# Tile 0 of layer 2 in plain fp32, and a reordered start, in an eight-core CIN tower

**Trace summary.** The page is one execution under the profiler, slowest core; times in us unless marked ns, Lnnn a source line. Parts: engine busy times, 40 slices in busy tenths (PEclk is TensorE's granted clock), DMA queues, the critical chain, the costliest instruction groups (busy, mean ns, idle before and its releaser), DMA issues.

```text
span 112.4 us, 1961 instructions; the slowest of 8 cores (110.6 to 112.4 us)
## 1 busy us (share of the span) xinstructions
PE 106.6 (95%) x643; PEld 80.7 (72%) x643; DVE 70.3 (63%) x198; ACT 66.5 (59%) x213; POOL 70.6 (63%) x72
## 2 busy tenths in 40 slices
PE   4999997899899999999999999999999999999992
PEld 2334494577678888588878878778888787678890
DVE  1001477999536963594899769847896877954021
ACT  4030228975772459989544898775757998552030
POOL 1776247779999769989998795900966381760000
PEclk9999999999999999999999999999999999999999
DMA  3785799200000000000000004999960000000000
GB/s 35 161 245 133 186 248 303 91 4 8 3 6 3 6 3 1 2 0 9 5 0 4 1 4 94 299 334 290 246 208 7 0 0 0 0 6 0 6 0 0
DMA packets 3450, 8.29 MB, mean 74 GB/s; under 512 B 1151, under 2 KB 1976, under 8 KB 3312
## 3 DMA queue, kind: packets, MB, share of 16 engines
q1 hardware_dynamic: 2672, 7.98, 24.9%
q0 software_dynamic: 768, 0.18, 1.6%
HBM read 8.16 MB, written 0.00 MB: 73 GB/s over the span
## 4 chain that ended last, share of the span: by engine, by line
PE 83%; DVE 6%; ACT 5%; DMA 4%; issue 1%; DVEq 0%
PE group_ps L698 15%; PE group_ps L703 13%; PE group_ps L706 13%; PE x_ps L686 10%; PE x_ps L773 10%; ACT parts L452 4%; PE s_ps L725 4%; DMA e_sb<-in_tables,rows_sb 4%; DVE w_lo L513 3%; PE pair_ps L733 2%; PE pair_ps L652 2%; PE pair_ps L666 2%; PE turn_ps L676 2%; PE x_ps L733 2%; PE group_ps L754 2%; PE s_ps L666 1%
## 5 line engine op out<-in xcount | busy, mean ns | idle before, releaser
L452 ACT ACTIVATE parts<-group_ps,x0c 128x128 f32<-128x128 f32 x176 | 49.2, 395 | 19.6 <-PE group_ps L706 19.2
L565 DVE SCALAR_TENSOR_TENSOR parts<-group_ps,x0c,parts 128x128 f32<-128x128 f32 x136 | 37.6, 342 | 11.1 <-PE group_ps L706 8.3
L421 POOL TENSOR_TENSOR parts<-parts 128x512 f32<-128x512 f32 x25 | 32.2, 1289 | 16.0 <-ACT parts L452 14.9
L698 PE MATMUL group_ps<-w_hi,x_hi 128*128 128x512 f32 x80 | 36.4, 455 | 0.5 <-ACT x_hi L442 0.4
L703 PE MATMUL group_ps<-w_lo,x_hi 128*128 128x512 f32 x80 | 31.2, 390 | 0.5 <-DVE w_lo L513 0.4
L371 POOL DMA_INDIRECT e_sb<-in_tables,rows_sb x24 | 24.8, 1032 | 10.1 <-PE pair_ps L652 2.7
L706 PE MATMUL group_ps<-w_hi,x_lo 128*128 128x512 f32 x80 | 30.9, 386 | 0.0
L698 PEld LDWEIGHTS group_ps<-w_hi,x_hi 128*128 128x128 f32 x80 | 15.0, 188 | 5.8 <-ACT parts L452 1.2
L703 PEld LDWEIGHTS group_ps<-w_lo,x_hi 128*128 128x128 f32 x80 | 15.1, 189 | 3.5 <-DVE w_lo L513 1.2
L706 PEld LDWEIGHTS group_ps<-w_hi,x_lo 128*128 128x128 f32 x80 | 15.0, 188 | 3.0
L686 PE MATMUL x_ps<-z_sb,w_sb 117*128 117x256 f32 (+1 forms) x70 | 15.3, 341 | 0.0
(11 more groups left out here) (65 smaller groups left out, 83.7 us busy)
## 6 DMA issues: line engine op xcount, KB each, us to landing
w_raw<-in_w SPq DMA_DIRECT2D x1, 2496.0 KB
w_raw<-in_w SPq DMA_DIRECT2D x3, 512.0 KB, 5.5
wt_sb<-in_wt SPq DMA_DIRECT2D x1, 768.0 KB
w_raw<-in_w SPq DMA_DIRECT2D x2, 256.0 KB, 3.7
wt_sb<-in_wt SPq DMA_DIRECT2D x1, 512.0 KB
w_raw<-in_w SPq DMA_DIRECT2D x1, 448.0 KB
w_raw<-in_w0a SPq DMA_DIRECT2D x1, 409.5 KB
w_raw<-in_w0b SPq DMA_DIRECT2D x1, 409.5 KB
```

The lines of the kernel that those rows point to most:

```text
L421: nc.gpsimd.tensor_tensor(place(t, 1), place(t, 1), place(t, k), ALU.add).then_inc(pool_sum, 1)
L452: last = nc.scalar.activation(field(t, k, j), by_two(bank[:, j * MAPS:(j + 1) * MAPS]), ACT.Copy, scale=x0c[:, t, lo + j:lo + j + 1])
L565: nc.vector.scalar_tensor_tensor(out=field(t, None, j), in0=by_two(group_ps[n % 4][:, j * MAPS:(j + 1) * MAPS]), scalar=x0c[:, t, lo + j:l ...
L698: nc.tensor.matmul(to, x1_hi[:, cols], w_high, start=True, stop=False)
```

**Starting point.**

| what | value |
|---|---|
| median of 3 runs | 114.52 us (113.91 to 114.59) |
| the profiled execution's own time | 114.19 us |
| its span on the slowest core | 112.4 us (cores 110.6 to 112.4) |
| TensorE busy | 106.6 us (95%) |
| VectorE busy | 70.3 us (63%) |
| ScalarE busy | 66.5 us (59%) |
| GpSimd busy | 70.6 us (63%) |
| granted TensorE clock, every slice | 9 tenths or more |

**Reference program.**

```python
e = stack([tbl_f[ids[:, f]] for f in range(39)], axis=1)          # (512, 39, 16), fp32
x0 = xk = e
for W in (f0, f1, f2):                                            # 39*39 x 128, 128*39 x 128, 128*39 x 128
    z = einsum('bfd,bgd->bfgd', x0, xk).reshape(b, f * g, d)
    xk = einsum('bpd,pm->bmd', z, W); outs.append(xk)
z = sum(concatenate(outs, axis=1), axis=-1)                       # (512, 384)
h = maximum(concatenate([z, dense_ctx], axis=1) @ W_top1 + b_top1, 0)
y = maximum(h @ W_top2 + b_top2, 0) @ W_top3
```

**Modification.** All ten groups of tile 0 use one fp32 matmul each, of a plain copy of x1 (x1_raw) and of w1 as it lands; the split parts of w1 are first read in tile 1, and the steps that make them move to later places. The matmuls on zeros are seven, then one of 256 columns behind the landing of w0's second half, then the rows of x0. For chunk 0 VectorE splits x0 straight from the bank as soon as the rows are done, and ScalarE's copy of it comes behind the split. The columns of x0 (x0c) are made by one fp32r matmul per tile from the split x0, with 40 columns of a tile in PSUM in place of 39; chunk 0's stand behind layer 1. Places of other steps and two owner lists move by a few groups.

```diff
-OWNERS = ('AAVVAAVVAA', 'AAVVAVAVAA', 'AAAVAVAVAA', 'AAVVAVAVAV', 'AVAVAAVVAV', 'VAAVAAAVVA', 'AVVAAVAVAV',
+OWNERS = ('AAVVAAVVAA', 'AAVVAVAVAA', 'AAVAAVAVAA', 'AAVVAVAVAV', 'AVAVAAVVAV', 'VAAVAAAVAV', 'AVVAAVAVAV',
...
-HIGH_AT = {2: -1, 3: -1, 4: 2, 5: 3}
-LOW_AT = {2: -1, 3: 0, 4: 2}
-POOL_LOW_AT = {5: 1}
+IN_FP32 = 10
+HIGH_AT = {0: -2, 1: -2, 2: 0, 3: 1, 4: 3, 5: 5}
+LOW_AT = {0: -2, 1: -1, 2: 2, 3: 4, 4: 6}
+POOL_LOW_AT = {5: 6}
-ROWS_AT = {1: 1, 2: 9, 3: 27, 4: 49}
-SHIFT_AT = {1: (3, 3), 2: (12, 13, 13, 14), 3: (31, 31, 33, 34), 4: (51, 51, 54, 54)}
-COLS_AT = {1: 4, 2: 11, 3: 34, 4: 50}
-Z_AT = {1: (4, 6), 2: (12, 12, 13, 14), 3: (32, 33, 33, 33), 4: (50, 53, 53, 53)}
+ROWS_AT = {1: 0, 2: 9, 3: 27, 4: 49}
+SHIFT_AT = {1: (3, 5), 2: (12, 13, 13, 14), 3: (31, 31, 33, 34), 4: (51, 51, 54, 54)}
+COLS_AT = {1: 6, 2: 11, 3: 36, 4: 50}
+Z_AT = {1: (5, 6), 2: (12, 12, 13, 16), 3: (32, 33, 33, 33), 4: (50, 52, 52, 52)}
...
-WARM_UP = (9, 1, 0)
+WARM_UP = (7, 1)
...
             def copy_a(c):
+                if c == 0:
+                    act.wait_ge(x0_two_ready, 1)
                 act.wait_ge(a_done, c + 1)
...
+            def raw_x1():
+                act.wait_ge(x1_step, STEPS)
+                nc.scalar.activation(x1_raw[:, :], x1_ps[:, 0:TCOLS], ACT.Copy).then_inc(x1_raw_ready, 1)
...
             copy_a(0)
-            high_w1(0)
+            for p in HIGH_AT:
+                if HIGH_AT[p] == -2:
+                    high_w1(p)
+            raw_x1()
             copy_x0c(0)
-            high_w1(1)
             high_x1(0)
...
             def split_x0(c):
                 n = CHUNKS[c] * D
-                dve.wait_ge(a_ready, c + 1)
+                if c == 0:
+                    dve.wait_ge(a_done, 1)
+                else:
+                    dve.wait_ge(a_ready, c + 1)
                 nc.vector.tensor_copy(x0_hi[:, 0:n], pair_ps[0:2 * F0, 0:n]).then_inc(x0_hi_ready, 1)
...
             def columns_of_x0(c):
-                pe.wait_ge(a_ready, c + 1)
+                pe.wait_ge(x0_two_ready, c + 1)
...
-                    mm = nc.tensor.matmul(turn_ps[:, F0 * t:F0 * (t + 1)], a_sb[0:F0, TCOLS * t:TCOLS * (t + 1)], eye,
+                    mm = nc.tensor.matmul(turn_ps[:, (F0 + 1) * t:(F0 + 1) * (t + 1)], x0_two[:, TCOLS * t:TCOLS * (t + 1)], sel_b_sb[:, 0, 0:F0 + 1],
                                           start=True, stop=True)
...
-                if t == 0:
+                if t == 0 and g < IN_FP32:
+                    pe.wait_ge(w1_in[piece], 16)
+                    return nc.tensor.matmul(to, x1_raw[:, :], w1_raw[:, lo:hi, :].rearrange("g f m -> g (f m)"),
+                                            start=True, stop=True)
+                new = t == 0 or t == 1 and g < IN_FP32
+                if new:
                     pe.wait_ge(w1_hi_ready, piece + 1)
...
             pe.wait_ge(idle_ready, 1)
             warm_up(WARM_UP[0], x1_ps)
             pe.wait_ge(consts_in, 16)
+            pe.wait_ge(w0_in[1], 16)
+            warm_up(1, x1_ps, 256)
             rows_of_x0(0)
-            warm_up(WARM_UP[1], x1_ps)
+            warm_up(WARM_UP[1], x1_ps, 256)
             pe.wait_ge(sel_b_ready, 1)
             for i in range(len(PIECES[0])):
                 shift_x0(0, i, 0)
-            columns_of_x0(0)
-            warm_up(WARM_UP[2], x1_ps)
             pe.wait_ge(w0_ready, 1)
             for k in range(STEPS):
                 layer_1(0, k)
+            columns_of_x0(0)
```

More of the change, by code:

```diff
@@ L64 @@
 W1_PIECES = ((0, 4), (4, 8), (8, 16), (16, 24), (24, 32), (32, F0))
-HIGH_AT = {2: -1, 3: -1, 4: 2, 5: 3}
-LOW_AT = {2: -1, 3: 0, 4: 2}
-POOL_LOW_AT = {5: 1}
-ROWS_AT = {1: 1, 2: 9, 3: 27, 4: 49}
-SHIFT_AT = {1: (3, 3), 2: (12, 13, 13, 14), 3: (31, 31, 33, 34), 4: (51, 51, 54, 54)}
-COLS_AT = {1: 4, 2: 11, 3: 34, 4: 50}
-Z_AT = {1: (4, 6), 2: (12, 12, 13, 14), 3: (32, 33, 33, 33), 4: (50, 53, 53, 53)}
-L1_AT = {1: (7, 7, 7, 8, 8, 8, 8), 2: (13, 13, 14, 14, 15, 15, 17), 3: (33, 33, 34, 34, 35, 37, 37), 4: (52, 53, 54,
-         54, 55, 56, 57)}
+IN_FP32 = 10
[6 more added lines that the diff above has]
+Z_AT = {1: (5, 6), 2: (12, 12, 13, 16), 3: (32, 33, 33, 33), 4: (50, 52, 52, 52)}
+L1_AT = {1: (7, 7, 7, 8, 8, 8, 8), 2: (13, 13, 14, 15, 15, 15, 17), 3: (33, 33, 34, 34, 35, 37, 37), 4: (52, 53, 54,
+         54, 54, 55, 57)}
 LEFT = (0, 0, 0, 0, 0, 0, 0, 0)
-SUM_AT = (26, 34, 36, 45, 53, 66, 75, 80)
-S_AT = [28, 37, 41, 49, 60, 69, 78]
+SUM_AT = (26, 34, 35, 45, 53, 65, 75, 80)
+S_AT = [28, 37, 43, 49, 60, 69, 79]
 FIRST_GATHERS = 6
-GATHER_GROUP = (1, 1, 5, 7, 9, 11, 13, 15, 17, 25, 29, 32, 35, 38, 39)
-SUM_DELAY = (2, 0, 0, 0, 0, 0, 0, 0)
-DIAG_GROUP = (0, 9, 19, 29, 39, 45, 55, 61)
+GATHER_GROUP = (1, 1, 5, 7, 9, 11, 13, 15, 17, 25, 27, 32, 35, 38, 39)
+SUM_DELAY = (2, 0, 0, 0, 0, 1, 0, 0)
+DIAG_GROUP = (0, 8, 18, 28, 40, 44, 54, 62)
 HALF = BC // 2
@@ L229, in dlrm_tower @@
         w1_lo = sb("w1_lo", [128, F0, MAPS], f32r)
+        x1_raw = sb("x1_raw", [128, TCOLS])
         x1_hi = sb("x1_hi", [128, COLS], f32r)
@@ L255, in dlrm_tower @@
         sel_a = consts_sb[0:ROWS, SEL_A:EYE].rearrange("p (s r) -> p s r", s=3)
-        eye = consts_sb[0:F0, EYE:EYE + F0]
         mask = consts_sb[:, MASK:MASK + TE]
@@ L308, in dlrm_tower @@
         z_ready, x1_step = sem("z_ready"), sem("x1_step")
+        x1_raw_ready = sem("x1_raw_ready")
         x1_hi_ready, x1_lo_ready, sum0_done = sem("x1_hi_ready"), sem("x1_lo_ready"), sem("sum0_done")
@@ L436, in copy_x0c @@
                 act.wait_ge(x0c_done, c + 1)
-                nc.scalar.activation(x0c[:, lo:hi, 0:F0], turn_ps[:, F0 * lo:F0 * hi].rearrange("p (t f) -> p t f", f=F0),
+                nc.scalar.activation(x0c[:, lo:hi, 0:F0], turn_ps[:, (F0 + 1) * lo:(F0 + 1) * hi].rearrange("p (t f) -> p t f", f=F0 + 1)[:, :, 0:F0],
                                      ACT.Copy).then_inc(x0c_ready, 1)
@@ L466, in _ @@
             copy_a(0)
-            high_w1(0)
+            for p in HIGH_AT:
+                if HIGH_AT[p] == -2:
+                    high_w1(p)
+            raw_x1()
             copy_x0c(0)
-            high_w1(1)
             high_x1(0)
             for p in HIGH_AT:
-                if HIGH_AT[p] < 0:
+                if HIGH_AT[p] == -1:
                     high_w1(p)
@@ L590, in _ @@
                 products(0, i)
-            low_w1(0)
+            for p in LOW_AT:
+                if LOW_AT[p] == -2:
+                    low_w1(p)
             low_x1(0)
             sum_x1(0)
-            low_w1(1)
             for p in LOW_AT:
-                if LOW_AT[p] < 0:
+                if LOW_AT[p] == -1:
                     low_w1(p)
@@ L659, in shift_x0 @@
                     pe.wait_ge(x0_two_ready, c + 1)
-                    pe.wait_ge(a_ready, c + 1)
+                    if c > 0:
+                        pe.wait_ge(a_ready, c + 1)
+                if to is pair_ps and c == 0:
+                    pe.wait_ge(a_ready, 1)
                 if c > 0 and i > 1:
@@ L695, in group @@
                 piece = [p for p, (a, b) in enumerate(W1_PIECES) if a <= lo < b][0]
-                if t == 0:
+                if t == 0 and g < IN_FP32:
[4 more added lines that the diff above has]
+                if new:
                     pe.wait_ge(w1_hi_ready, piece + 1)
                 nc.tensor.matmul(to, x1_hi[:, cols], w_high, start=True, stop=False)
-                if t == 0 and piece in POOL_LOW_AT:
+                if new and piece in POOL_LOW_AT:
                     pe.wait_ge(w1_lo_pool, list(POOL_LOW_AT).index(piece) + 1)
-                elif t == 0:
+                elif new:
                     pe.wait_ge(w1_lo_ready, piece + 1)
@@ L768, in layer_h2, with warm_up @@
                     mm.then_inc(h2_done, 1)
-            def warm_up(n, to):
+            def warm_up(n, to, size=512):
                 for _ in range(n):
-                    nc.tensor.matmul(to[:, :], idle_sb[:, 0:128], idle_sb[:, :], start=True, stop=True)
+                    nc.tensor.matmul(to[:, 0:size], idle_sb[:, 0:128], idle_sb[:, 0:size], start=True, stop=True)
             pe.wait_ge(idle_ready, 1)
@@ L790, in _ @@
                 c = chunk_of(t)
-                if g == 0:
+                if n == 0:
+                    pe.wait_ge(x1_raw_ready, 1)
+                elif g == 0 or n == IN_FP32:
                     pe.wait_ge(x1_hi_ready, c + 1)
@@ L794, in _ @@
                     bank_read(n)
-                group(group_ps[n % 4], t, g, c + 1 if g == 0 else None).then_inc(group_done, 1)
+                group(group_ps[n % 4], t, g, c + 1 if g == 0 or n == IN_FP32 else None).then_inc(group_done, 1)
                 for c in range(1, len(CHUNKS)):
```

**Predicted.** TensorE is all but gapless from tile 1, so the first 31 us decide, with VectorE limiting the saving. The start's 2.0 us plus tile 0's net 0.7 make 2.7, giving 111.8 us, range 110.8 to 113.2.

**After the run.** Change in run time: +2.1%.

The changed kernel takes 117.15 us (116.25 to 118.03, 4 runs) against 114.56 us (113.91 to 114.92) before: ratio 1.0208, 95% interval 1.0122 to 1.0295. It is slower by 2%, and the forecast was 2.4% faster. Every ratio here leaves out slow executions (one die over 1% behind the other at a lower clock, or a time over 1.5% above the kernel's fastest), while the medians and the counts of cores further down take all, so a ratio is not the quotient of two medians.

What follows compares the result with a forecast made beforehand.

Steps and rivals of the forecast that it cites:

- The start saves 2.0 us: Before layer 1: rows of x0 1.3 us earlier, VectorE's split about 0.38, columns 0.34 out of the way; about 2.0 us.
- Tile 0 saves 0.7 us net of the dearer fp32 matmuls: In tile 0: ten fp32 groups cost 1.5 us more, 2.2 us of TensorE waits go; net 0.7 us saved.
- Behind tile 0 little changes: From tile 1's first group TensorE is all but gapless, so later places matter little; no saving counted.
- the 2.7 of the sum: Whole kernel: the start's 2.0 us and tile 0's net 0.7 make 2.7 us saved in all.
- Matmuls on zeros are time that can be cut to the landing, at unchanged prices: At the start: four records fewer save some 1.7 us, a half-size one gives back 0.43; rows 1.3 us earlier.
- The way to the slower side: Tile 1: banks and x1's low part released late, some 2 us of waits, about 116 us; slower by over 1%: 0.05.

**Why the prediction was wrong.**

The main cause of the measured outcome is TensorE's granted clock. The changed kernel cuts the matmuls on zeros to seven and half-sized ones, so TensorE waits 0.4 to 1.5 us for the landing of w0 on six of the eight cores of the profile, 0.2 more on some for the gather, and some 0.4 for VectorE's split. On 11 of 40 core records, at least one in every execution, the clock then falls to half (0.50, from 14.2 to 24.2 us on the slowest core of the profile), and such a core ends at 114.6 us in the median against 109.5 for the others. With the old matmuls on zeros put back and all else of the change kept, no core of 32 fell and the kernel took 112.55 us against 114.22 before; with the new ones alone put into the kernel before, 47 of 80 cores fell and it took 115.90 us. Either wait filled by itself was nearly enough: with 512 columns of zeros behind the rows in place of 256, one core of 32 fell (112.09 us), and with nine matmuls on zeros ahead of the landing in place of seven, none (112.81 us).

The Trainium skill, on the page TensorE: Matmul & The Clock Gate, section "Part 1: The HAM clock gate", says that a gate sets the rate by how busy the engine has been recently, with 1.2 and 2.4 GHz as its two states. The traces agree: 0.50 and 1.00 are the levels in the records. Its section "Why this matters for your kernels" warns of an idle gap between bursts of matmuls; here no single gap decided, and no sum of gaps either. In the changed kernel's profile core 5 fell behind waits of 0.74, 0.21 and 0.41 us, 1.36 in all, and core 1 kept its clock through 1.47 and 0.41, 1.88 in all.

Point by point, by core 7 of the two profiles, which kept its clock and so shows what the rest of the steps were worth:

- *The start saves 2.0 us.* It saved 1.32 (layer 2's first group at 16.23 in place of 17.55). The rows of x0 came 0.71 us earlier and not 1.3: w0 landed at 10.76 where 10.68 was counted on, and from the restart of the zeros to the rows it took 0.78 us where 0.43 was counted. The split ahead of ScalarE's copy gave 0.17 and not 0.38, the columns behind layer 1 gave 0.44 where 0.34 was counted.
- *Tile 0 saves 0.7 us net of the dearer fp32 matmuls.* It saved 0.62: from the first group of tile 0 to the first of tile 1 took 12.89 us where it had been 13.51, with a full fp32 group at 0.91 us where 0.86 was counted. (At 0.86 against three times 0.23 ten groups cost some 1.7 us more, and the sum had 1.5.)
- *Behind tile 0 little changes.* Another 0.46 us came off (80.88 from tile 1 to the end, where it had been 81.34), so that core 7 ends 2.4 us earlier, at 110.0. That is near the 2.7 of the sum partly by luck, as the start gave 0.7 us less than counted and the stretch behind tile 0, counted at nothing, 0.46 more.
- *Matmuls on zeros are time that can be cut to the landing, at unchanged prices.* This step failed. The sum took the 10.99 us of zeros as a stretch to shorten, at the full-clock price, and did not ask what the engine would do while it waited for what they had covered. Every later term was priced at full clock, and on the core that sets the time layer 1 took 3.30 us in place of the 1.80 of core 7, tile 0's first group came at 18.89 in place of 16.23, and the end 5.1 us later.
- *The way to the slower side: the work on w1's parts would hold up the banks in tile 1, for about 116 us.* The time was near and the reason was not: on core 7 tile 1 ran with a wait of only 0.20 us in its first groups, and the rest of the change, those moves among them, was faster than before by 1.1% when the zeros were restored.

The fp32 groups seem to have a part in the size. In the kernel before with the new zeros alone, cores that fell were 1.5 us longer than the others (112.7 against 111.2 in the median span), in the changed kernel 5.1 (114.6 against 109.5); among cores of the same mean clock, 0.97, it is 1.4 and 5.0. Not all of it is the clock's: core 5's rows were 0.69 us later than core 7's while both were at full clock. Within tile 0 TensorE was idle for 1.37 us of 13.51 in the kernel before and for 0.40 of 12.89 in the changed one (core 7), so the three-pass tile 0 had waits that could hide much of a slow clock, and the fp32 tile 0 has few left. That the missing waits are the reason is argued from these rows and was not tried by itself.

What stays open is which core falls. The two that fell in the changed kernel's profile had the latest landings, 11.36 and 11.40 us by VectorE's first use, against 9.90 to 10.76 on the others. But in the kernel before with the new zeros alone the core with the earliest landing (10.04 us) fell, and one with a landing at 10.69 and waits of 1.10 and 0.67 us kept its clock. Five of 120 records of the kernel before, with the old zeros, fell too.

**What to carry to other kernels.**

Matmuls on zeros in front of a wait are part of the schedule: before cutting them, look up every wait that they covered, and those behind them, on all cores, because with eight cores the unluckiest one is the time. Filling the 0.41 us wait behind the rows cost nothing on the path and by itself turned 117.15 us into 112.09 in the median (three of four executions took 112.03 to 112.09, the fourth 117.80). And read spans and granted clocks of all cores first: six cores here were faster than before, which the one time hides.

**What the runs showed of the hardware that was not expected.**

In the changed kernel the clock fell on a core whose TensorE had been idle for only 1.36 us of 3.55, in pieces of 0.21 to 0.74 us, and it stayed at half for 10 us in which the engine was busy 9.67 us; another core, idle for 1.88 us in two pieces at the same place of the program, kept its clock. It falls core by core, not die by die: one core of each die in the profile. And the landing of the same load differs by 1.5 us between the cores of one execution (9.90 to 11.40 us), more than the change had hoped to save there.
